# A per-sample scale moved from ScalarE and VectorE to GpSimd, between the scatters of a mixture-of-experts router

## The chip, the cores and the metric

One Trainium2 chip, one core. The metric is the device time of one execution in microseconds.

## What is computed

A feed-forward block with a style-conditioned convolution in front of it, added to its input. For 128 samples of 32 channels and 512 positions:

```python
out = x
for i, typ in enumerate(('same', 'upsample', 'same', 'downsample')):
    out = _layer(out, style, weights[i], biases[i], mod_w[i], mod_b[i], typ)
# in _layer: s = style @ mw.T + mb; weight = SCALE * w * s[:, None, :, None]
#            weight *= rsqrt(sum(weight**2) + EPS);  a 3-tap convolution per sample (and a blur)
# then, with the rows of out (4096 tokens of 512 values) as tokens x:
scores = sigmoid(x @ gate_w.T) + bias          # 16 experts
topk_w, topk_idx = top_k(scores, 4);  topk_w /= sum(topk_w)
z = silu(x @ Wg[e].T) * (x @ Wu[e].T)          # per expert, 256 wide
y = sum over the 4 experts of (z * weight) @ Wd[e].T
y = y + (silu(x @ Sg.T) * (x @ Su.T)) @ Sd.T   # shared expert
return input + y
```

Instead of scaling the weights of the first layer by s, the kernel scales that layer's input: every element of sample b is multiplied by s[channel, b].

## The kernel before

Products are made in float32 accuracy from pairs: each operand is a rounded part (hi, type float32r) and the remainder (lo), and TensorE adds hi*hi, hi*lo and lo*hi.

**Two stages.** The convolution stage works on G = 32 groups of NB = 4 samples, 128 tokens each. `body(g)` runs, on every engine, layer 0 of group g+1, layers 1 and 2 of group g, layer 3 of group g-1, and the routing scores and the shared expert of group g-2. The expert stage behind it takes the routed tokens in jobs of 256, gathers their rows, and adds the outputs into the result. Bodies 0 to 4 and 29 on are written out; bodies 5 to 28 are a loop of ROUNDS - 1 = 6 passes of R = 4 bodies, in which pass `it` has the bodies 4*it+5 to 4*it+8 (u = 0 to 3).

**The first layer's input.** SyncE loads group g+3 into one of two buffers `xraw` in body g (L347), after the group that used the buffer has been read. ScalarE's `first_in(g+2)` in body g makes the hi part, `x0_hi = copy(s * xraw)`, with four instructions of 128x130 (L520), since each sample has its own scale. VectorE's `first_in` makes the lo part, `xraw * s - x0_hi`, in four more (L709). TensorE wants them at the start of body g+1 (layer 0 of group g+2). On ScalarE, `first_in` is followed in order by the evacuation of the first half of layer 2 (L526), by the copy of the transposed z of the shared expert (`zt_hi`, L582), for which TensorE's down projection waits, and by the evacuation of the second half. VectorE makes `zt_lo` (L907) after it has split the first half of layer 2. In the next body ScalarE evacuates layers 0 and 1 (L526) and then turns to `xt_hi` (L560), VectorE to `xt_lo` (L890).

**The routing.** VectorE makes the routing of four groups at once: `choose` in u = 0, `mark` in u = 1 (writes `entry`, token and weight), `settle` and `places` in u = 2, at whose end, the end of body 4*it+7, `place_ready` is sent. GpSimd then scatters the entries into `lists` in device memory: `scatter(home, r, ...)` issues four indirect transfers (L399) for group r of the four. `home` is the buffer of `place` and `entry`: 0 and 1 for the single groups at the end, 2 in the loop, 3 for the last four groups. Apart from constants at the start, GpSimd does nothing else until the expert stage.

**Counting semaphores.** `x2_ready` and `x3_ready` rise by 4 in each body: body g has sent its last when they stand at 4*(g+1). `x_loaded0` and `x_loaded1` rise by 16 for each load.

Of the kernel before, what the change touches and what calls it, by code (L numbers as in the profile page):

```python
# [17 lines left out]
def mk_adaln_ffn(nc, x, xq, styleT, taps, placed_taps, small, modT, gateT, Wup, Wdn, Sup, Sdn, out):  # L18
# [37 lines left out]
    with ExitStack() as ctx:  # L56
# [10 lines left out]
        def sem(name):  # L67
# [95 lines left out]
        col_i = sb("col_i", [P, R, TOPK], I32)  # L163
        place = sb("place", [P, 4, R, TOPK], I32)
        entry = sb("entry", [P, 4, R, TOPK, 2])

# [26 lines left out]
                 "raw_loaded w_hi w_lo fill_written "  # L193
                 "x_loaded0 x_loaded1  base_loaded0 base_loaded1 x0_hi x0_lo "
                 "l0_done l1_done l2_done l3_done t1_ready t2_ready t3_ready h_ready "
# [178 lines left out]
        def _(pool):  # L374
# [11 lines left out]
                               pattern=[[1, P]], channel_multiplier=-1).then_inc(S["iota_done"], 1)  # L386

            pool.wait_ge(S["fill_written"], 16 * 2)

# [6 lines left out]
            def scatter(home, r, done):  # L396
                land(pool)
                for k in range(TOPK):
                    pool.indirect_dma_start(  # L399
                        out=lists, out_offset=bass.IndirectOffsetOnAxis(ap=place[:, home, r, k:k + 1], axis=0),  # L400
                        in_=entry[:, home, r, k, :], in_offset=None).then_inc(S[done], 16)


            with pool.Fori(0, ROUNDS - 1) as it:
                pool.wait_ge(S["place_ready"], it + 1)
                for r in range(R):
                    if r == 1 or r == R - 1:
                        pool.wait_ge(S["x2_ready"], it * (4 * R) + 4 * (R + 4 + r // 2) + 4)
                    scatter(2, r, "scattered")
            pool.wait_ge(S["place_ready"], ROUNDS)  # L410
            scatter(3, 0, "scattered")
            for r in range(R):
                if r:
                    scatter(3, r, "scattered")
                pool.wait_ge(S["place_ready"], ROUNDS + r + 1)
                scatter(r % 2, 0, f"scattered{r % 2}")
# [76 lines left out]
        def _(act):  # L493
# [20 lines left out]

            def first_in(g, par, k):

                act.wait_ge(S[f"x_loaded{par}"], 16 * (k + 1))
                land(act)
                for b in range(NB):
                    r = act.activation(x0[0][:, b], xraw[:, par, b], ACT.Copy, scale=s[:, 0, bass.ds(g * NB + b, 1)])  # L520
                r.then_inc(S["x0_hi"], 1)

# [14 lines left out]
            def body(g, it, u):  # L537
# [38 lines left out]
                if within(g, 0, G - 2):  # L576
                    act.wait_ge(S["l0_done"], g + 2)
                    first_in(g + 2, odd, half(g, it, u, -2))
                for ph in range(2):
# [13 lines left out]
            act.wait_ge(S["s_ready"], 1)  # L593
            first_in(0, 0, 0)

# [5 lines left out]
            for n in range(2, 4):  # L601
                act.wait_ge(S["mixed_ready"], n - 1)
                matrix_hi(n)
            first_in(1, 1, 0)
            act.wait_ge(S["gate_loaded"], 16)
# [55 lines left out]
        def _(dve):  # L661
# [44 lines left out]
            def first_in(g, par):  # L706
                dve.wait_ge(S["x0_hi"], g + 1)
                for b in range(NB):
                    r = dve.scalar_tensor_tensor(out=x0[1][:, b], in0=xraw[:, par, b], scalar=s[:, 0, bass.ds(g * NB + b, 1)],  # L709
                                                 in1=x0[0][:, b].bitcast(F32), op0=ALU.mult, op1=ALU.subtract)  # L710
                r.then_inc(S["x0_lo"], 1)

# [133 lines left out]
            def body(g, it, u):  # L846
# [13 lines left out]
                def routing():  # L860
                    if many:
                        places(number, (number - ROUNDS - 1) % 2 if many < R else 3 if early else 2, many)
                    if stage and early and g > LAST:
                        last = g - LAST - 1
                        choose(ROUNDS + last, 1 if last else R)
                        if last:
                            mark((last - 1) % 2, (f"scattered{(last - 1) % 2}", 16 * TOPK) if last > 2 else None, 1)
                        else:
                            mark(3, None, R)
                    elif not early and u == 0:  # L870
# [476 lines left out]
```

## Time and profile before

| | |
|---|---|
| median of 3 runs | 1215.87 us (1214.73 to 1217.88) |
| profiled execution: its time, its span | 1215.87 us, 1214.2 us |
| TensorE busy (matmuls) | 1132.9 us, 93% |
| VectorE, ScalarE, GpSimd busy | 799.9, 517.7, 537.7 us |
| mean granted TensorE clock | 0.969 of full |

The span goes from the first to the last instruction. A granted clock of 1.00 is 2.4 GHz and 0.50 is 1.2 GHz. Matmuls are pipelined, so their durations overlap and the distance between two starts tells more than the duration. PEld is TensorE's loading of weights, DVE is VectorE, ACT is ScalarE, POOL is GpSimd, SPq is the queue of transfers that SyncE issues. Of a wait, "<-" names what it ended with.

### The profile page before, as it was taken

To read this page: it belongs to the slowest core of one execution; us is meant where nothing else is said; L and a number is where in the kernel's file an instruction comes from. 1 tells how busy PE (TensorE), PEld (TensorE's weight loads), DVE (VectorE), ACT (ScalarE), POOL (GpSimd) and SP (SyncE) were. 2 spreads that over 40 slices of the span, in tenths; PEclk is the share of its full clock that TensorE was granted. 3 is DMA by queue.
4 is the path that set the end of the run, shared out by engine and by line. 5 is a ranking of instruction groups with operands and counts; after the bars stand their busy time and mean duration, and the time that the engine had idled before them with its cause. 6 is when DMAs were issued, how large, how long until landed. Compare 5 with 4: busy or idle time off the path is not lost. (4 is left out here: it accounts for less than half of the span.)

```text
span 1214.2 us, 24748 instructions
## 1 busy us (share of the span) xinstructions
PE 1132.9 (93%) x7149; PEld 998.9 (82%) x7150; DVE 799.9 (66%) x2043; ACT 517.7 (43%) x1245; POOL 537.7 (44%) x635
## 2 busy tenths in 40 slices
PE   4999999999999998619999999999999999999995
PEld 2787877778787887419999999999998889999995
DVE  8767777777787877546565655656566665555653
ACT  5766666666666664203232323323233332222321
POOL 1000314140405051645656666565665556665663
PEclk7999999999999999759999999999999999999998
DMA  7765555666655553136677666767667777666664
GB/s 234 185 156 149 146 139 145 148 146 148 146 144 143 143 130 88 35 108 146 121 158 118 139 137 113 158 118 147 125 111 197 156 157 126 112 110 111 109 119 69
DMA packets 140377, 163.58 MB, mean 135 GB/s; under 512 B 31456, under 2 KB 97088, under 8 KB 138816
## 3 DMA queue, kind: packets, MB, share of 16 engines
q0 software_dynamic: 35696, 74.34, 33.9%
q1 hardware_dynamic: 104320, 88.63, 27.3%
q10 hardware_dynamic: 336, 0.32, 0.1%
q8 instruction: 10, 0.16, 0.1%
q14 instruction: 15, 0.12, 0.0%
HBM read 74.58 MB, written 55.18 MB: 107 GB/s over the span
## 5 line engine op out<-in xcount | busy, mean ns | idle before, releaser
L399 POOL DMA_INDIRECT lists<-entry,place x128 | 127.8, 998 | 379.6 <-DVE place L844 328.5
L1247 PE MATMUL bank<-xt_hi,wup_hi 128*128 128x256 f32 x1104 | 278.1, 284 | 1.7 <-issue 1.7
L1247 PE MATMUL bank<-xt_hi,wup_lo 128*128 128x256 f32 x1104 | 278.1, 284 | 0.0
L441 POOL DMA_INDIRECT out_rows<-yb,sid x140 | 226.3, 1616 | 92.3 <-DVE yb L1030 68.3
L1247 PEld LDWEIGHTS bank<-xt_hi,wup_hi 128*128 128x128 f32 x1104 | 212.4, 192 | 5.8 <-issue 3.3
L1247 PEld LDWEIGHTS bank<-xt_hi,wup_lo 128*128 128x128 f32 x1104 | 212.8, 193 | 2.5
L526 ACT ACTIVATE t<-bank,cB,cA 128x256 f32<-128x256 f32 (+1 forms) x384 | 172.1, 534 | 71.1 <-PE bank L221 65.6
L428 POOL DMA_INDIRECT xg<-h_rows,gid x140 | 141.8, 1013 | 123.3 <-PE bank L1225 83.7
L1251 PE MATMUL bank<-xt_lo,wup_hi 128*128 128x256 f32 x1104 | 177.9, 284 | 0.0
L637 ACT ACTIVATE zt_hi<-z 128x256 fp32r<-128x256 f32 x138 | 57.6, 417 | 229.3 <-DVE z L1020 229.3
L1251 PEld LDWEIGHTS bank<-xt_lo,wup_hi 128*128 128x128 f32 x1104 | 152.9, 193 | 0.0
L1030 DVE TENSOR_SCALAR yb<-bank,all_lists 128x512 f32<-128x512 f32 x138 | 99.7, 748 | 80.3 <-DMA out_rows<-yb,sid 46.2
L633 ACT ACTIVATE sg<-bank 128x256 f32<-128x256 f32 x138 | 52.6, 381 | 215.1 <-PE bank L1251 215.0
L1263 PE MATMUL bank<-wdn_hi,zt_hi 128*128 128x512 f32 x276 | 115.1, 417 | 2.5 <-ACT zt_hi L637 2.5
L214 PE MATMUL bank<-x_hi,cwt_hi 128*128 128x512 f32 (+1 forms) x256 | 100.8, 397 | 8.7 <-ACT x_hi L520 6.9
L1265 PE MATMUL bank<-wdn_hi,zt_lo 128*128 128x512 f32 x276 | 108.7, 394 | 0.0
L1263 PE MATMUL bank<-wdn_lo,zt_hi 128*128 128x512 f32 x276 | 107.8, 391 | 0.0
L1020 DVE TENSOR_TENSOR z<-z,bank 128x256 f32<-128x256 f32 x138 | 58.1, 421 | 64.7 <-PE bank L1251 63.2
L704 DVE TENSOR_TENSOR zt_lo<-z,zt_hi 128x256 fp32r<-128x256 f32 x138 | 58.7, 425 | 61.9 <-ACT zt_hi L637 61.9
L214 PE MATMUL bank<-x_hi,cwt_lo 128*128 128x512 f32 (+1 forms) x256 | 98.4, 384 | 0.0
L1001 DVE TENSOR_TENSOR xt_lo<-bank,xt_hi 128x512 fp32r<-128x512 f32 x140 | 90.3, 686 | 11.6 <-ACT xt_hi L620 7.4
L221 PE MATMUL bank<-x_lo,cwt_hi 128*128 128x512 f32 (+2 forms) x384 | 94.5, 353 | 3.3 <-DVE x_lo L709 3.3
(203 smaller groups left out, 2081.5 us busy)
## 6 DMA issues: line engine op xcount, KB each, us to landing
x<-x1p SPq DMA_DIRECT2D x64, 384.0 KB
wraw<-in_Wup SPq DMA_DIRECT2D x11, 1024.0 KB, 7.4
xraw<-in_xq SPq DMA_DIRECT2D x32, 260.0 KB, 2.9
xbase<-in_x SPq DMA_DIRECT2D x32, 256.0 KB, 2.8
h_rows<-hrow SPq DMA_DIRECT2D x128, 64.0 KB
out_rows<-orow SPq DMA_DIRECT2D x32, 256.0 KB, 2.0
x<-x1p SPq DMA_DIRECT2D x64, 127.0 KB
wdraw<-in_Wdn SPq DMA_DIRECT2D x11, 512.0 KB, 9.1
```

Of the source, the lines that this page charges most:

```text
L214: r = pe.matmul(dst, lhs[a if data_moves else 0], rhs[0 if data_moves else a], start=n == 0 and a == 0, stop=False)
L221: r = pe.matmul(dst, lhs[0 if data_moves else 1], rhs[1 if data_moves else 0], start=False, stop=last and n == len(terms) - 1)
L399: pool.indirect_dma_start(out=lists, out_offset=bass.IndirectOffsetOnAxis(ap=place[:, home, r, k:k + 1], axis=0), in_=entry[:, home, r, k, ...
L428: pool.indirect_dma_start(out=xg[:, u, :], out_offset=None, in_=h_rows, in_offset=bass.IndirectOffsetOnAxis(ap=gid[:, u:u + 1], axis=0)).t ...
L441: pool.indirect_dma_start(out=out, out_offset=bass.IndirectOffsetOnAxis(ap=sid[:, u:u + 1], axis=0), in_=yb[:, u, :], in_offset=None, comp ...
L526: r = act.activation(dst[:, n], src[:, n], ACT.Identity, scale=cA[:, l, bass.ds(g * NB + b, 1)], bias=cB[:, l, bass.ds(g * NB + b, 1)])
L1001: dve.tensor_tensor(xt[1][:, u].rearrange("p c t -> p (c t)"), bank[4 + u][:], xt[0][:, u].rearrange("p c t -> p (c t)").bitcast(F32), ALU ...
L1030: dve.tensor_scalar(yb[:, u, :], bank[6 + u][:], all_lists[:, bass.ds(at + u, 1), 1], None, ALU.mult).then_inc(S["b_y"], 1)
L1247: pe.matmul(dst, lhs[a], rhs[0], start=k == 0 and a == 0, stop=False)
L1251: r = pe.matmul(dst, lhs[0], rhs[1], start=False, stop=k == HC - 1)
L1263: pe.matmul(bank[6 + u][:], zt[0][:, u, c, :], wdn[b][a][:, c, :], start=c == 0 and a == 0, stop=False)
L1265: r = pe.matmul(bank[6 + u][:], zt[1][:, u, c, :], wdn[b][0][:, c, :], start=False, stop=c == IC - 1)
```

## The change

GpSimd multiplies `xraw` by the scale in place, one `tensor_tensor` of 128x520 for a group (`scaled`), and sends a new semaphore `xs_ready`. ScalarE's `first_in` waits for that and copies once, VectorE's subtracts once. GpSimd's products stand between its scatters: the first eight groups before the loop, then four in each pass, for groups 4*it+8 to 4*it+11. The scatters' waits are changed, and home 3 is dropped: the last four groups use home 2, with a wait for the scatters of the loop.

```diff
@@ -161,8 +161,8 @@
         key_i = sb("key_i", [P, R, TOPK], I32)
         lane_i = sb("lane_i", [P, R, TOPK], I32)
         col_i = sb("col_i", [P, R, TOPK], I32)
-        place = sb("place", [P, 4, R, TOPK], I32)
-        entry = sb("entry", [P, 4, R, TOPK, 2])
+        place = sb("place", [P, 3, R, TOPK], I32)
+        entry = sb("entry", [P, 3, R, TOPK, 2])
 
         cnt = sb("cnt", [P, E])
         over = sb("over", [P, E, E])
@@ -191,7 +191,7 @@
         names = ("style_loaded taps_loaded placed_loaded0 placed_loaded1 placed_loaded2 bias_loaded gate_loaded iota_done consts_done dve_step mixed_ready pos_ready "
                  "s_psum wts_hi wts_lo dem_psum sqrt_done s_ready s2_ready scales_ready "
                  "raw_loaded w_hi w_lo fill_written "
-                 "x_loaded0 x_loaded1  base_loaded0 base_loaded1 x0_hi x0_lo "
+                 "x_loaded0 x_loaded1 xs_ready base_loaded0 base_loaded1 x0_hi x0_lo "
                  "l0_done l1_done l2_done l3_done t1_ready t2_ready t3_ready h_ready "
                  "x1_ready x1_stacked x2_ready x3_ready xt_t xt_hi xt_lo up_done sg_ready z_ready "
                  "logits_done sig_ready mask_ready prefix_done place_ready zt_t zt_hi zt_lo down_done "
@@ -385,6 +385,16 @@
             pool.affine_select(out=tri[:], in_=tri[:], compare_op=ALU.is_gt, fill=0.0, base=0,
                                pattern=[[1, P]], channel_multiplier=-1).then_inc(S["iota_done"], 1)
 
+            def scaled(g, par, k):
+                pool.wait_ge(S[f"x_loaded{par}"], 16 * (k + 1))
+                land(pool)
+                pool.tensor_tensor(xraw[:, par], xraw[:, par], s[:, 0, bass.ds(g * NB, NB)].rearrange("p (b a) -> p b a", a=1).broadcast_to([P, NB, VP]),
+                                   ALU.mult).then_inc(S["xs_ready"], 1)
+
+            pool.wait_ge(S["s_ready"], 1)
+            for g in range(2):
+                scaled(g, g % 2, g // 2)
+
             pool.wait_ge(S["fill_written"], 16 * 2)
 
             pool.dma_start(h_rows[T + P:T + 2 * P, :], zrow[:]).then_inc(S["scattered"], 16)
@@ -400,18 +410,28 @@
                         out=lists, out_offset=bass.IndirectOffsetOnAxis(ap=place[:, home, r, k:k + 1], axis=0),
                         in_=entry[:, home, r, k, :], in_offset=None).then_inc(S[done], 16)
 
+            for g in range(2, 2 * R):
+                scaled(g, g % 2, g // 2)
 
             with pool.Fori(0, ROUNDS - 1) as it:
-                pool.wait_ge(S["place_ready"], it + 1)
+                coming = lambda r: (it * R + (2 * R + r), r % 2, it * (R // 2) + (2 * R + r) // 2)
                 for r in range(R):
-                    if r == 1 or r == R - 1:
-                        pool.wait_ge(S["x2_ready"], it * (4 * R) + 4 * (R + 4 + r // 2) + 4)
+                    if r == 0:
+                        scaled(*coming(0))
+                        scaled(*coming(1))
+                        pool.wait_ge(S["place_ready"], it + 1)
+                    else:
+                        pool.wait_ge(S["x2_ready" if r == 2 else "x3_ready"], it * (4 * R) + 4 * (R + 3 + r // 2) + 4)
                     scatter(2, r, "scattered")
+                    if r == 1 or r == 2:
+                        scaled(*coming(r + 1))
+            assert (ROUNDS - 1) * R + 2 * R == G
             pool.wait_ge(S["place_ready"], ROUNDS)
-            scatter(3, 0, "scattered")
+            scatter(2, 0, "scattered")
             for r in range(R):
                 if r:
-                    scatter(3, r, "scattered")
+                    pool.wait_ge(*((S["x3_ready"], (LAST + 1 + r) * 4 + 4) if LAST + 1 + r < G else (S["h_ready"], G)))
+                    scatter(2, r, "scattered")
                 pool.wait_ge(S["place_ready"], ROUNDS + r + 1)
                 scatter(r % 2, 0, f"scattered{r % 2}")
 
@@ -512,13 +532,11 @@
             for n in range(2):
                 matrix_hi(n)
 
-            def first_in(g, par, k):
-
-                act.wait_ge(S[f"x_loaded{par}"], 16 * (k + 1))
+            def first_in(g, par):
+
+                act.wait_ge(S["xs_ready"], g + 1)
                 land(act)
-                for b in range(NB):
-                    r = act.activation(x0[0][:, b], xraw[:, par, b], ACT.Copy, scale=s[:, 0, bass.ds(g * NB + b, 1)])
-                r.then_inc(S["x0_hi"], 1)
+                act.activation(x0[0][:], xraw[:, par], ACT.Copy).then_inc(S["x0_hi"], 1)
 
             def evac(g, samples, src, dst, l, done):
 
@@ -575,7 +593,7 @@
                     scores()
                 if within(g, 0, G - 2):
                     act.wait_ge(S["l0_done"], g + 2)
-                    first_in(g + 2, odd, half(g, it, u, -2))
+                    first_in(g + 2, odd)
                 for ph in range(2):
                     if ph == 1 and stage:
                         act.wait_ge(S["zt_t"], g - 1)
@@ -591,7 +609,7 @@
                     scores()
 
             act.wait_ge(S["s_ready"], 1)
-            first_in(0, 0, 0)
+            first_in(0, 0)
 
             act.wait_ge(S["dem_psum"], 1)
             act.activation(dv[:].rearrange("p l g -> p (l g)"), bank[4][:, 0:NL * B], ACT.Sqrt,
@@ -601,7 +619,7 @@
             for n in range(2, 4):
                 act.wait_ge(S["mixed_ready"], n - 1)
                 matrix_hi(n)
-            first_in(1, 1, 0)
+            first_in(1, 1)
             act.wait_ge(S["gate_loaded"], 16)
             act.activation(gwt[:, :, 0, :], gnat[:], ACT.Copy).then_inc(S["wts_hi"], 1)
 
@@ -705,10 +723,7 @@
 
             def first_in(g, par):
                 dve.wait_ge(S["x0_hi"], g + 1)
-                for b in range(NB):
-                    r = dve.scalar_tensor_tensor(out=x0[1][:, b], in0=xraw[:, par, b], scalar=s[:, 0, bass.ds(g * NB + b, 1)],
-                                                 in1=x0[0][:, b].bitcast(F32), op0=ALU.mult, op1=ALU.subtract)
-                r.then_inc(S["x0_lo"], 1)
+                minus(x0[1][:], xraw[:, par], x0[0][:]).then_inc(S["x0_lo"], 1)
 
             for n in range(2):
                 matrix_lo(n)
@@ -859,14 +874,14 @@
 
                 def routing():
                     if many:
-                        places(number, (number - ROUNDS - 1) % 2 if many < R else 3 if early else 2, many)
+                        places(number, 2 if many == R else (number - ROUNDS - 1) % 2, many)
                     if stage and early and g > LAST:
                         last = g - LAST - 1
                         choose(ROUNDS + last, 1 if last else R)
                         if last:
                             mark((last - 1) % 2, (f"scattered{(last - 1) % 2}", 16 * TOPK) if last > 2 else None, 1)
                         else:
-                            mark(3, None, R)
+                            mark(2, ("scattered", 16 * TOPK * R * (ROUNDS - 1) + 16), R)
                     elif not early and u == 0:
                         choose(it + 1, R)
                     elif not early and u == 1:
```

## Rows read from the trace of the kernel before

**Rows 1.** Busy us (count) of PE, PEld, DVE, ACT, POOL; PEclk, DMA, GB/s
```profile
200.00:300.00 100.00, 98.29 (x525) 79.97 (x524) 78.35 (x248) 64.02 (x161) 28.90 (x29) 1.00 0.58 141
```

**Rows 2.** Waits, 60 to 480 us: us in total, times, longest us
```profile
ACT t L526 <- PE bank L221: 56.8, 24, 2.7
...
PE bank L214 <- ACT xt_hi L560: 5.2, 18, 0.3
...
PE bank L221 <- DVE xt_lo L890: 3.0, 2, 1.7
```

**Rows 3.** Timeline of GpSimd, one pass: start us, duration us, instruction, idle before
```profile
195.16 1.16 POOL L399 DMA_INDIRECT lists<-entry,place  x1 [35.52 <-DVE place L844]
...
204.47 0.97 POOL L399 DMA_INDIRECT lists<-entry,place  x1 [0.30 <-issue]
205.74 0.97 POOL L399 DMA_INDIRECT lists<-entry,place  x1 [0.30 <-issue]
```

**Rows 4.** Timeline of GpSimd, first scatter of the last pass
```profile
429.98 1.16 POOL L399 DMA_INDIRECT lists<-entry,place  x1 [35.49 <-DVE place L844]
```

**Rows 5.** Timeline of ScalarE in the same body as rows 3
```profile
199.89 0.38 ACT L573 ACTIVATE sg<-bank 128x256 f32<-128x256 f32 x1 [1.84 <-PE bank L221]
200.17 1.28 ACT L520 ACTIVATE x_hi<-xraw,s 128x130 fp32r<-128x130 f32 x4
201.54 1.02 ACT L526 ACTIVATE t<-bank,cB,cA 128x256 f32<-128x256 f32 x2
203.33 0.38 ACT L582 ACTIVATE zt_hi<-bank 128x256 fp32r<-128x256 f32 x1 [0.77 <-PE bank L1078]
```

**Rows 6.** Timeline of VectorE in the same body
```profile
201.60 1.15 DVE L709 SCALAR_TENSOR_TENSOR x_lo<-xraw,s,x_hi 128x130 fp32r<-128x130 f32 x4 [0.41 <-ACT x_hi L520]
...
203.97 0.42 DVE L907 TENSOR_TENSOR zt_lo<-bank,zt_hi 128x256 fp32r<-128x256 f32 x1
```

**Rows 7.** Groups by form: count, busy us, mean ns of one, idle before
```profile
L704 DVE TENSOR_TENSOR x_lo<-t,x_hi 128x512 fp32r<-128x512 f32 x115 | 79.7, 693 | 3.3
...
L560 ACT ACTIVATE xt_hi<-bank 128x512 fp32r<-128x512 f32 x29 | 18.3, 632 | 0.0
...
L383 POOL TENSOR_SCALAR_AFFINE_SELECT ident<-ident 128x128 f32<-128x128 f32 x1 | 0.3, 292 | 0.2 <-POOL ones L381 0.2
```

**Rows 8.** Timeline of ScalarE in the body of rows 4
```profile
434.99 1.28 ACT L520 ACTIVATE x_hi<-xraw,s 128x130 fp32r<-128x130 f32 x4
```

**Rows 9.** Timeline of SyncE's queue in the body of rows 3
```profile
202.18 0.37 SPq L347 DMA_DIRECT2D xraw<-in_xq  x1
```

**Rows 10.** Transfers by line: count, KB each, median us from issue to landing
```profile
xraw<-in_xq SPq DMA_DIRECT2D x32, 260.0 KB, 2.9
```

**Rows 11.** Timeline of TensorE in the body of rows 3
```profile
203.83 0.26 PE L1194 MATMUL bank<-gwt,xt_hi 128*128 128x32 f32 x1
...
203.94 0.48 PE L214 MATMUL bank<-wdn_hi,zt_hi 128*128 128x512 f32 x1
...
204.95 0.62 PE L221 MATMUL bank<-wdn_hi,zt_lo 128*128 128x512 f32 x2
```

**Rows 12.** Busy time where the granted clock changes (columns of rows 1)
```profile
14.00:16.00 2.00, 0.00 (x0) 0.00 (x0) 1.40 (x4) 0.99 (x4) 0.00 (x0) 1.00 1.06 416
16.00:18.00 2.00, 0.00 (x0) 0.00 (x0) 1.90 (x5) 0.00 (x0) 0.10 (x1) 0.59 0.51 162
496.00:498.00 2.00, 1.20 (x4) 0.67 (x4) 1.54 (x12) 0.38 (x1) 1.42 (x2) 0.91 0.03 1
506.00:508.00 2.00, 2.00 (x7) 1.57 (x6) 0.00 (x0) 0.00 (x0) 1.39 (x3) 0.53 0.01 1
```

**Rows 13.** Timeline of TensorE at half clock, 503 to 506 us
```profile
503.14 0.77 PE L214 MATMUL bank<-wup_hi,xt_hi 128*128 128x512 f32 x1 [0.74 <-ACT xt_hi L560]
...
505.41 0.63 PE L214 MATMUL bank<-wup_lo,xt_hi 128*128 128x512 f32 x1
505.83 0.63 PE L214 MATMUL bank<-wup_hi,xt_hi 128*128 128x512 f32 x1
```

## The prediction

> **What bounds the kernel now.** I read the busy time by stretch first. In a stretch out of the middle of the convolution stage (60 to 480 us) TensorE is busy 98.29 of 100 us at the full granted clock, VectorE 78.35, ScalarE 64.02 and GpSimd 28.90 [rows 1]. So the stage goes at TensorE's pace, and of VectorE and ScalarE only a wait that reaches TensorE can cost or give anything. The waits of the same stage say which do: TensorE waits for ScalarE's xt_hi 18 times, 0.3 us at most, and for VectorE's xt_lo twice [rows 2]. All of TensorE's gaps are 1.7 us in 100. The expert stage behind 540 us has no line of the change in it; it only starts later or earlier.
>
> Then I read GpSimd by its timeline, because the change gives it work on a path that it was not on. In each pass of the loop it issues four scatters of four indirect transfers each. In one pass the first of 16 starts at 195.16, the eighth at 204.47, the ninth at 205.74 [rows 3]: 1.27 us apiece, 5.1 us for the four of one r, 10.58 us from the first start to the point where something else can follow the eighth. The passes are alike: four passes later the first starts at 429.98 [rows 4], so a pass is (429.98 - 195.16) / 4 = 58.7 us and a group 14.68 us. The loop has six (ROUNDS - 1). All of them wait for place_ready, which the DVE sends at the end of body 4*it+7.
>
> **The change part by part.**
>
> *The scale moves to GpSimd.* ScalarE's four L520 of 128x130 (1.28 us together) become one copy of 128x520, VectorE's four L709 (1.15 us) one subtraction [rows 5, 6]. A 128x512 copy of ScalarE takes 632 ns and a 128x512 subtraction 693 ns [rows 7], so I put 0.62 us for the copy and 0.70 us for the subtraction. That frees 0.66 us of ScalarE and 0.45 us of VectorE in each group. On TensorE it is worth nothing: the evacuation behind L520 starts at 201.54 and its output is wanted late, the next that TensorE wants is zt_hi at 203.33, which ScalarE had been waiting 0.77 us for z's transposes to begin [rows 5]; and the waits for xt_hi and xt_lo start from TensorE's own layer 0, for which ScalarE idles, up to 2.7 us, before it works on [rows 2]; time freed ahead of that idle only makes the idle longer.
>
> *The product itself.* The trace has no wide two-input operation on GpSimd. From below, it is no faster than VectorE's 0.69 us for 128x512. From above, the affine select of 128x128 takes 292 ns with one input [rows 7]; one of 520 elements, with nothing taken off for the fixed part, would be 292 * 520 / 128 = 1.19 us, and twice that for two inputs 2.4 us. I take 1.2 us, since of the two rows the affine select is GpSimd's own and its fixed part about makes up for the second input, and keep 0.7 and 2.4. The Trainium skill (GPSIMD Engine Reference, section 3, Performance versus the Vector engine) has a two-input add of 2048 float32 at 4497 ns against VectorE's 2293 ns; by it 520 elements are an estimated 1.14 us, which no row of this trace shows, and the sum would be less by 0.4 us.
>
> *Where it stands in GpSimd's order.* This decides. In the new loop GpSimd waits for place_ready (end of body 4*it+7), issues r = 0, waits for x3_ready 16*it+32, which is body 4*it+7's own x3 and so has passed before place_ready, issues r = 1, and only then calls scaled(coming(2)), the product for group 4*it+10. ScalarE wants that group in body 4*it+8, in the same body in which the scatters run. The old L520 for it starts at 200.17, 5.01 us after the first scatter at 195.16 [rows 3, 5]; in the last pass 434.99 - 429.98 = 5.01 us as well [rows 4, 8]. The product can begin only 10.58 us after the first scatter. Its data is no cause: the load issued at 202.18 in this body is already that of the next group, 4*it+11, and lands in 2.9 us [rows 9, 10], so that of group 4*it+10 was there a body earlier.
>
> The other three products of a pass are in time. Groups 4*it+8 and 4*it+9 come ahead of the place_ready wait, and are done about 1.5 us after their loads land, 8 us before use. Group 4*it+11 comes after r = 2, at some 205.74 + 1.2 + 0.3 + 5.1 = 212.3 and done by 213.6, wanted a body after 200.17 at 214.9, plus whatever the stall has added. So one product in four is late.
>
> *What a late product costs.* In times of the pass at 195: product starts 205.74, ends 206.94; ScalarE's copy starts 207.04 instead of 200.17 and ends 207.66. Queued behind it on ScalarE are L526 (1.02 us) and then L582 zt_hi (0.38 us) [rows 5]: zt_hi starts about 208.6 instead of 203.33, ends 208.98. TensorE's first product with zt_hi starts at 203.94 with nothing idle ahead of it, 0.23 us after the end of zt_hi (203.33 + 0.38) [rows 5, 11]; now it starts no later than that behind zt_hi, I say 0.15 us, at 209.1. That is a stall of 5.2 us. Next late is zt_lo: VectorE has x0_lo by 208.4, gets the first half from L526 at 208.7, and from there to zt_lo it has 203.97 - (201.60 + 1.15) = 1.22 us and 0.42 us for L907 itself [rows 6], so 210.3, where TensorE at full clock wants it at 209.1 + 204.95 - 203.94 = 210.1 [rows 11]: 0.2 us more, 5.4 us in all. VectorE is then 210.3 - 204.4 = 5.9 us behind its old times and TensorE 5.4; I let VectorE's waits of the rest of the body take the 0.5 us. The next group's chain on ScalarE starts from TensorE's layer 0 again, and a stage that TensorE bounds gives nothing back. With 0.7 us for the product it is 4.9 us, with 2.4 us it is 6.6 us.
>
> *The clock.* The granted clock is full from 14 to 16 us with TensorE idle and falls at about 16.4 us (0.59 on average from 16 to 18); near 497.6 us it falls in a stretch in which TensorE is busy 1.20 of 2 us [rows 12]. The second says that a gap of 5.2 us is more than enough. It comes back at about 507.9 us, in a run of matmuls that began at 503.14 [rows 12, 13], 4.8 us of work at half. Matmuls of 512 columns follow each other by 0.42 us at half and by (204.95 - 203.94) / 4 = 0.25 us at full [rows 11, 13]; each us worked at half loses 0.4 us. I take 4 us at half behind each stall, since part of the way back may lie in the stall: 1.6 us, of which 0.2 us cover the wait for zt_lo. Bounds: 0, and 4.8 * 0.4 = 1.9 us.
>
> *Startup, waits and homes.* At the start the sqrt on ScalarE comes behind the first product and copy: 1.2 + 0.1 + 0.62 against 1.28 us, 0.6 us later; VectorE's 0.45 us shorter second subtraction gives most back, so +0.2 us, bounds -0.3 and +1.5. Home 3 becomes home 2 with a wait on the sixth pass's scatters: these end in body 28, the wait is at the end of body 29, so nothing. The new waits in the last rounds name x3_ready and h_ready of bodies that end before the place_ready ahead of them: nothing.
>
> *The sum.* (5.4 + 1.6 - 0.2) = 6.8 us a pass, six passes: 40.8 us, plus 0.2: 41 us. The profiled execution took 1215.87 us for a span of 1214.2, and its time is also the median of the runs: 1215.9 + 41 = 1257 us.
>
> **The rivals.**
>
> A. *The clock holds through the stall.* Then 6 * 5.4 + 0.2 = 33 us: 1249 us. For it: at 16.4 us it fell at least 2.4 us into an idle time, and the stall is not much longer than that. Against it: the drop near 497.6. Chance 0.13.
>
> B. *GpSimd and VectorE hold each other up.* The products of groups 4*it+8 and 4*it+9 run beside VectorE's busy half of the body, and behind it lies routing work, after which VectorE starts the chain to xt_lo that TensorE already waits for [rows 2]. If VectorE stood for the whole 1.2 us less the 0.45 us that it saves, 12 bodies would lose 0.75 us: 9 us on top, 1266 us. No row shows an arithmetic operation of GpSimd beside VectorE here. The Trainium skill (GPSIMD Engine Reference, section 1, row "SBUF interfaces" of its table) says the two share them and contend when VectorE has two SBUF inputs, as x_lo has. Chance 0.12.
>
> C. *Nothing is late.* If the eight scatters are issued in far less time, or ScalarE's later work takes it up, the product is hidden: 1216 us. Against it are the 1.27 us apiece, the same in every pass. Chance 0.07.
>
> D. *Faster.* If the product came in time, and ScalarE's and VectorE's freed time did reach the waits for xt_hi and xt_lo, TensorE could gain its gaps, 1.7% of 430 us, 7 us: 1209 us. It decides only when product and scatters fit into the 5.01 us. Chance 0.05.
>
> The forecast itself has 0.63. Its own range goes from the short product with 1 us at half (4.9 + 0.4, six times: 32 us) to the long one with 4.8 us at half (6.6 + 1.9 - 0.2, six times: 50 us): 1248 to 1266 us. What can be told from no change is about 0.3%, 3.6 us. Slower are the forecast, A and B: 0.88; same is C, 0.07; faster is D, 0.05. The range leaves out C and D and takes A and B in: 1242 to 1270 us.
>
> **What would show it.** Right: in each of six bodies GpSimd's new product starts right behind the eighth scatter, ScalarE waits some 7 us ahead of its copy for it, TensorE has one gap of about 5 us ending at zt_hi, and the clock is at half behind it; the other bodies keep 14.68 us. Copy and subtraction are one each of some 0.62 and 0.70 us. Wrong: bodies of even length, six gaps of another size, VectorE operations stretched where the product runs (B), or full clock behind the gap (A). I would be wrong most of all if the scatters were quicker beside the new code, or the product took several us.

## The result

| | before | after |
|---|---|---|
| median, us | 1216.57 (1214.73 to 1217.88, 4 runs) | 1262.57 (1261.3 to 1268.32, 4 runs) |
| span of the profiled execution, us | 1214.2 | 1261.3 |
| mean granted TensorE clock | 0.969 | 0.963 |

The ratio is 1.0389 [1.0354, 1.0423]: the change costs 46 us, where 41 were forecast. The forecast place and mechanism are there, but they make up some 35 us of the 46. The rest comes from a second mechanism, which the prediction had only as a rival.

**The passes.** GpSimd's timeline after the change, the second pass of the loop and the start of the last (start us, duration us, instruction, idle before):

```profile
206.88 1.29 POOL L409 DMA_INDIRECT lists<-entry,place  x1 [19.09 <-DVE place L859]
...
216.11 0.97 POOL L409 DMA_INDIRECT lists<-entry,place  x1 [0.30 <-issue]
217.11 1.06 POOL L391 TENSOR_TENSOR xraw<-xraw,s 128x520 f32<-128x520 f32 x1
218.34 1.00 POOL L409 DMA_INDIRECT lists<-entry,place  x1 [0.17 <-issue]
...
470.74 1.33 POOL L409 DMA_INDIRECT lists<-entry,place  x1 [19.07 <-DVE place L859]
```

The product for group 4*it+10 stands behind the eighth scatter, 217.11 - 206.88 = 10.23 us after the first (10.58 were forecast; it follows without the 0.3 us between scatters), and takes 1.06 us. A pass is (470.74 - 206.88) / 4 = 65.97 us against 58.7 before [rows 3, 4]; over all of the loop it is 66.05 us, 7.3 us more. From the loop's first scatter to the first of the last four groups the six passes take 43.9 us more than before; the loop's first scatter itself starts 4.0 us later, and what is behind the loop is 0.8 us shorter. That adds up to the 47.1 us between the two spans.

**The stall.** ScalarE, then TensorE in that body, answering to rows 5 and 11:

```profile
211.75 0.38 ACT L591 ACTIVATE sg<-bank 128x256 f32<-128x256 f32 x1 [1.82 <-PE bank L221]
218.30 0.64 ACT L539 ACTIVATE x_hi<-xraw 128x520 fp32r<-128x520 f32 x1 [6.17 <-POOL xraw L391]
218.84 1.00 ACT L544 ACTIVATE t<-bank,cB,cA 128x256 f32<-128x256 f32 x2
219.74 0.38 ACT L600 ACTIVATE zt_hi<-bank 128x256 fp32r<-128x256 f32 x1
```

```profile
215.67 0.26 PE L1209 MATMUL bank<-gwt,xt_hi 128*128 128x32 f32 x1
220.17 0.80 PE L214 MATMUL bank<-wdn_hi,zt_hi 128*128 128x512 f32 x1 [4.24 <-ACT zt_hi L600]
220.76 0.63 PE L214 MATMUL bank<-wdn_lo,zt_hi 128*128 128x512 f32 x1
221.19 0.63 PE L214 MATMUL bank<-wdn_hi,zt_hi 128*128 128x512 f32 x1
```

The copy waits 6.17 us for GpSimd, `zt_hi` comes behind it, and TensorE stands between two starts that were 0.11 us apart before [rows 11] and are 4.50 us apart now: a stall of 4.4 us. Behind it the matmuls follow each other by 0.43 us, at half clock.

**The clock.** Granted clock where it falls and comes back, in the second and the third pass (busy us and count of PE, PEld, DVE, ACT, POOL; PEclk, DMA, GB/s):

```profile
219.50:220.00 0.50, 0.00 (x0) 0.00 (x0) 0.23 (x2) 0.50 (x2) 0.35 (x1) 1.00 0.03 1
220.00:220.50 0.50, 0.33 (x1) 0.33 (x2) 0.46 (x2) 0.50 (x3) 0.50 (x1) 0.52 0.02 1
...
223.00:223.50 0.50, 0.50 (x3) 0.41 (x2) 0.50 (x1) 0.00 (x0) 0.48 (x2) 0.57 0.00 0
223.50:224.00 0.50, 0.50 (x4) 0.40 (x3) 0.50 (x1) 0.00 (x0) 0.50 (x1) 1.00 0.05 2
...
289.00:291.00 2.00, 2.00 (x6) 1.58 (x5) 1.96 (x4) 0.00 (x0) 1.07 (x1) 0.50 0.01 1
```

It is half from the first work behind the stall, in all six passes. The work done at half clock lasts 4.7, 3.3, 5.8, 4.2, 3.1 and 5.6 us, 4.4 on average. At 0.43 us a matmul where full clock has some 0.235, each us of it loses 0.45 us: 2.0 us a pass. Stall and clock are 6.4 of the 7.3 us.

**The waits and the middle of the stage.** Waits from 60 to 520 us (us in total, times, longest us), then the stretch of rows 1:

```profile
ACT x_hi L539 <- POOL xraw L391: 37.1, 6, 6.3
...
PE bank L214 <- ACT zt_hi L600: 25.5, 6, 4.3
...
PE bank L221 <- DVE xt_lo L905: 6.7, 12, 1.8
```

```profile
200.00:300.00 100.00, 89.05 (x443) 71.55 (x442) 68.15 (x185) 50.16 (x119) 39.06 (x38) 0.95 0.50 123
```

25.5 us of stall in six gaps are new. So are most of the waits for `xt_lo`: there were two before the change, 3.0 us together [rows 2], and there are 12 now. They are no effect of the stall, since a kernel that has the stall alone has two again (below); they come from what follows.

**GpSimd beside VectorE.** Three products of a pass, the first two in bodies without any stall, and the VectorE instructions that meet them:

```profile
172.01 1.05 POOL L391 TENSOR_TENSOR xraw<-xraw,s 128x520 f32<-128x520 f32 x1 [7.60 <-DMA xraw<-in_xq]
186.73 1.05 POOL L391 TENSOR_TENSOR xraw<-xraw,s 128x520 f32<-128x520 f32 x1 [13.66 <-DMA xraw<-in_xq]
...
223.28 1.07 POOL L391 TENSOR_TENSOR xraw<-xraw,s 128x520 f32<-128x520 f32 x1
```

```profile
172.19 0.90 DVE L722 TENSOR_TENSOR x_lo<-t3f,x_hi 64x4 fp32r<-64x4 f32 x1
...
186.74 1.07 DVE L939 CAST x_hi<-t3f 64x4 fp32r<-64x4 f32 x1
...
222.79 1.60 DVE L722 TENSOR_TENSOR x_lo<-t3f,x_hi 64x4 fp32r<-64x4 f32 x1
```

The subtraction of 64x4 takes 0.16 us where no product runs, the cast 0.17. Here one ends at 173.09, the product at 173.06, and the other at 187.81, its product at 187.78. The third, the longest, ends at 224.39, its product at 224.35. VectorE stands until GpSimd is through. The reverse is seen at the start of the kernel, where the product itself is stretched:

```profile
28.55 2.69 POOL L391 TENSOR_TENSOR xraw<-xraw,s 128x520 f32<-128x520 f32 x1 [8.59 <-DMA xraw<-in_xq]
```

It takes 2.69 us there against 1.05 alone. The Trainium skill (SBUF — State Buffer, section "SBUF: two separate sides") says that a VectorE instruction with two inputs in SBUF and a GpSimd instruction that reads SBUF contend for a shared pair of ports, which is an exclusive lock: whoever starts first has it for the whole instruction and the other is blocked. The subtraction has two such inputs, and the ends 0.03 us apart agree with the block. The order is not as plain: the third subtraction starts 0.49 us ahead of the recorded start of its product, behind a scatter of GpSimd, and is held to the product's end all the same. The cast has one input and is held just as long; why it is, no run here tells.

### The profile page after: what moved, and what is told of

Same layout as the page of the kernel before. It is cut to its first block and busy times, and to the rows that moved or that the text cites. A ratio compares the mean times of both kernels' runs of the same rounds, so it can differ in the third digit from the quotient of the medians.

```text
span 1261.3 us, 24476 instructions
## 1 busy us (share of the span) xinstructions
PE 1146.1 (91%) x7149; PEld 1008.8 (80%) x7150; DVE 805.2 (64%) x1947; ACT 495.3 (39%) x1149; POOL 576.1 (46%) x667
## 5 line engine op out<-in xcount | busy, mean ns | idle before, releaser
L391 POOL TENSOR_TENSOR xraw<-xraw,s 128x520 f32<-128x520 f32 x32 | 37.1, 1158 | 205.7 <-DMA xraw<-in_xq 199.5
L214 PE MATMUL bank<-x_hi,cwt_hi 128*128 128x512 f32 (+1 forms) x256 | 103.4, 408 | 9.0 <-ACT x_hi L539 7.2
L722 DVE TENSOR_TENSOR zt_lo<-z,zt_hi 128x256 fp32r<-128x256 f32 x138 | 58.7, 425 | 61.8 <-ACT zt_hi L655 61.8
L1240 PE MATMUL bank<-ident,xg 128*128 128x128 f32 x560 | 74.6, 276 | 25.5 <-issue 20.7
```

Source lines behind the costliest of these rows:

```text
L214: r = pe.matmul(dst, lhs[a if data_moves else 0], rhs[0 if data_moves else a], start=n == 0 and a == 0, stop=False)
L1240: r = pe.transpose(bank[4 + u][:, P * c:P * c + P], xg[:, u, P * c:P * c + P], ident[:])
```

## The experiments

Two theories stood against each other for the 46 us: all of it is the late place of one product in four (the forecast), or a part of it is the products themselves, wherever they stand. Every time below is a median; the kernel before, measured beside each, took 1216.35 to 1216.49 us. The diffs are against the changed kernel unless said.

**The late place alone.** The kernel before, whose scales stay on ScalarE and VectorE; GpSimd only clears a small tile behind the eighth scatter, and ScalarE waits for that ahead of `first_in` in the last body of a pass:

```diff
                     scatter(2, r, "scattered")
+                    if r == 1:
+                        pool.memset(token[:], 0.0).then_inc(S["late"], 1)
...
                     act.wait_ge(S["l0_done"], g + 2)
+                    if u == R - 1:
+                        act.wait_ge(S["late"], it + 1)
```

> The kernel before, with ScalarE's four scaled copies and VectorE's four scaled subtractions as they were and no product on GpSimd: in body 4*it+8 alone ScalarE's first_in also waits for a small memset of GpSimd that stands behind r = 1. Theory of the late place: ScalarE starts its copies 5.4 us late and TensorE has six gaps of about 4.2 us at zt_hi, with 2 us lost at half clock behind each: 1216.5 + 6 * 6.5 = 1255 us, with the start as in the kernel before. Rival, the product itself (its 1.1 us and its meeting with VectorE): this kernel has none, so it stays below 1230 us.

Measured: 1251.81 us, ratio 1.0283 [1.0266, 1.03]. Its waits from 60 to 520 us:

```profile
ACT x_hi L523 <- POOL token L412: 32.3, 6, 5.5
...
PE bank L215 <- ACT zt_hi L587: 24.5, 6, 4.2
...
PE bank L222 <- DVE xt_lo L895: 2.9, 2, 1.6
```

Six gaps of some 4.1 us, the clock falls in all six passes, and a pass is 64.81 us. The waits for `xt_lo` are two, as before the change. With no product in it at all the late order costs 35.4 us. That is the larger part of the 46, and it isn't all.

**The product ahead of the wait.** The product for group 4*it+10 is issued ahead of the wait for `place_ready`, that for 4*it+11 behind r = 1:

```diff
                         scaled(*coming(1))
+                        scaled(*coming(2))
                         pool.wait_ge(S["place_ready"], it + 1)
...
-                    if r == 1 or r == 2:
-                        scaled(*coming(r + 1))
+                    if r == 1:
+                        scaled(*coming(3))
```

> The changed kernel with the product for group 4*it+10 moved ahead of the wait for place_ready (order: three products, wait, r = 0, r = 1, fourth product, r = 2, r = 3). Nothing is taken out. Theory of the late place: the six gaps at zt_hi (4.2 to 4.3 us each in the trace) and the half clock behind each (3.1 to 5.8 us of work) go, about 6 * 6.5 = 39 us, and the time is 1222 to 1226 us, with what the start loses (4 us at the first scatter) still there. Rival, the product itself: GpSimd's arithmetic beside VectorE and ScalarE costs wherever it stands, so more than half of the 46 us stays and the time is above 1240 us.

Measured: 1227.94 us, ratio 1.0095 [1.0078, 1.0112]. The six gaps are gone and 34.6 us with them. Still 11.5 us stay, 2 more than the top of what was expected. TensorE's wait for `xt_lo` from 60 to 470 us, and the stretch of rows 1:

```profile
PE bank L221 <- DVE xt_lo L906: 8.0, 16, 0.7
```

```profile
200.00:300.00 100.00, 95.33 (x499) 76.59 (x497) 76.13 (x214) 57.51 (x136) 39.00 (x38) 1.00 0.58 145
```

The clock is full, no wait is longer than 0.7 us, and a pass is 60.32 us, 1.6 more than before. Small waits for VectorE make it: TensorE waits for `xt_lo` three times a pass, some 0.2, 0.6 and 0.7 us, where it waited for none in the loop before. One of them, from the product at 241.46 us on, VectorE first and then TensorE:

```profile
241.57 1.23 DVE L941 CAST x_hi<-t 128x512 fp32r<-128x512 f32 x1
```

```profile
250.45 1.20 PE L221 MATMUL bank<-wup_hi,xt_lo 128*128 128x512 f32 x4 [0.59 <-DVE xt_lo L906]
```

The cast takes 0.43 us where no product runs. From it to the end of `xt_lo` VectorE has no idle time, so its 0.8 us of delay stand ahead of `xt_lo`, and TensorE waits 0.59 us for that. The two kernels, order alone +35.4 and everything but the late order +11.5, add up to 46.9 us for a measured 46.0: the two costs are additive, and the late order's own price is some 35 us.

**How long a gap takes the clock down.** The product two scatters earlier, between the second and the third transfer of r = 1:

```diff
                 for k in range(TOPK):
+                    if k == 2 and between is not None:
+                        scaled(*between)
```

> The changed kernel with the product for group 4*it+10 behind the sixth scatter of a pass instead of the eighth: it is 2.55 us earlier, so the gap at zt_hi shrinks from 4.5 to about 2.0 us. It prices the clock apart from the stall. If the half clock goes with the gap (2.0 us too short for it), a pass is 60.3 + 2.0 = 62.3 us and the time 1227.9 + 12 = 1240 us; if it stays at half for 4.4 us of work behind the shorter gap too, 2 us more in each pass and 1252 us.

Measured: 1246.4 us, ratio 1.0242 [1.0225, 1.0259], between the two figures. TensorE's wait for `zt_hi` from 60 to 520 us, then the stretch behind each of the six gaps, with the granted clock after the five busy times:

```profile
PE bank L214 <- ACT zt_hi L602: 10.2, 6, 1.8
```

```profile
151.00:155.00 4.00, 3.99 (x11) 2.75 (x10) 3.64 (x11) 0.54 (x2) 3.08 (x4) 0.57 0.02 1
215.00:219.00 4.00, 3.83 (x17) 2.80 (x17) 2.92 (x10) 1.11 (x4) 3.08 (x4) 1.00 0.02 1
277.00:281.00 4.00, 3.84 (x10) 2.70 (x11) 3.62 (x12) 1.02 (x3) 3.09 (x4) 0.60 0.02 1
341.00:345.00 4.00, 3.82 (x16) 2.62 (x15) 3.35 (x11) 0.93 (x3) 3.02 (x3) 1.00 0.02 1
404.00:408.00 4.00, 4.00 (x12) 2.91 (x11) 3.53 (x11) 0.42 (x1) 3.02 (x4) 0.57 0.02 1
468.00:472.00 4.00, 3.82 (x19) 3.03 (x19) 2.88 (x10) 1.42 (x5) 3.08 (x4) 1.00 0.02 1
```

The clock is 0.57 to 0.60 behind three gaps of 1.7 to 1.8 us and full behind the other three. With gaps of 4.1 to 4.3 us, in the changed kernel and in the late order alone, it fell in all twelve. So the stall is what costs, with the clock as a surcharge that the shorter gap sometimes escapes.

**The product between r = 0 and r = 1.** A third place for it, behind the first four scatters. The product for group 4*it+11 stays behind r = 2, as in the changed kernel; the kernel with the product ahead of the wait had it behind r = 1:

```diff
-                    if r == 1 or r == 2:
-                        scaled(*coming(r + 1))
+                    if r == 0 or r == 2:
+                        scaled(*coming(3 if r else 2))
```

> The changed kernel with the product for group 4*it+10 behind r = 0 instead of r = 1. Theory of the late place: it then starts some 5.1 us after the first scatter where ScalarE wants it 5.0 us after, so ScalarE's copy is 1.1 us late, and since its copy is 0.65 us shorter and it idles 0.77 us ahead of zt_hi, TensorE waits for nothing: the same time as with the product ahead of the wait, within 2 us, and no gap at zt_hi over 0.3 us. Rival, each place among the scatters costs by its distance: half of the lateness is left and the time is 1235 to 1245 us.

Measured: 1234.89 us, ratio 1.0146 [1.0121, 1.017]; 7 us above the place ahead of the wait, where the same within 2 us was expected. ScalarE's wait for the product from 60 to 470 us, then VectorE and TensorE where the other product, that for group 4*it+11, runs (from 220.21 us, for 1.06 us):

```profile
ACT x_hi L539 <- POOL xraw L391: 6.6, 6, 1.2
```

```profile
219.98 1.32 DVE L897 TENSOR_TENSOR t<-t,edge 128x4 f32<-128x4 f32 x1
```

```profile
223.15 1.19 PE L221 MATMUL bank<-wup_hi,xt_lo 128*128 128x512 f32 x4 [1.11 <-DVE xt_lo L905]
```

The product is 1.1 us late for ScalarE, as expected, and TensorE has no gap at `zt_hi`. The other product is what costs. It holds a VectorE instruction of 128x4 just ahead of `xt_lo`, which takes 1.32 us for 0.16, and TensorE waits 1.1 to 1.2 us there in all six passes; at the place behind r = 1 the largest of its three waits is 0.7. A pass is 60.87 us instead of 60.32. Of the 6.0 us between the two profiled executions, 4.2 lie in the six passes and 0.9 each ahead of the loop and behind it. The parts outside the loop are no effect that can be told from chance: the loop of the late order alone, with nothing changed ahead of it, starts 1.0 us later than that of the kernel before.

**The products without any use of them.** The kernel before, to which GpSimd's products are added at the times of the load, at the places of the kernel that issues them ahead of the wait. They have 128x512 elements of other tiles and nobody reads them; VectorE waits once behind the stage for the last of them, which is done by then. Nothing is taken from ScalarE and VectorE:

```diff
+            def product(g, par, k):
+                pool.wait_ge(S[f"x_loaded{par}"], 16 * (k + 1))
...
+                pool.tensor_tensor(spread..., zrow..., s...broadcast..., ALU.mult).then_inc(S["late"], 1)
...
+                for r in range(3):
+                    product(*coming(r))
                 pool.wait_ge(S["place_ready"], it + 1)
```

> The kernel before with one product of 128x512 float32 on GpSimd for each group, at the times of the loads and never late, written to a tile that nobody reads; ScalarE and VectorE keep their own scaling. It prices the meeting of GpSimd and VectorE alone. Theory of the late place: VectorE operations of two inputs are stretched by up to 1 us where they meet it, but only the start and the bodies with routing pass that on: 0 to 8 us, 1217 to 1225 us. Rival, the product itself: over 1230 us.

Measured: 1237.52 us, ratio 1.0169 [1.0151, 1.0187], above what the forecast's theory allowed. Nothing in the stage waits for these products, and they cost 21 us, 7.9 of them ahead of the loop's first scatter (144.32 for 136.45 us). Two of its groups, 60 to 520 us:

```profile
L393 POOL TENSOR_TENSOR spread<-zrow,s 128x512 f32<-128x512 f32 x27 | 37.2, 1378 | 224.3 <-DMA xraw<-in_xq 224.2
...
L942 DVE CAST x_hi<-t3f 64x4 fp32r<-64x4 f32 x30 | 22.6, 754 | 1.0
```

A cast of 64x4 takes 754 ns on average. The 21 us are more than the 11.5 us of the kernel whose products stand at the same places. Two reasons offer themselves, and this run doesn't separate them: VectorE still has its four scaled subtractions, and these products take longer (1378 ns).

**The products in VectorE's idle time** (the gated kernel). In each body VectorE waits some 1.7 us for ScalarE's `sg` behind `xt_lo`. This kernel holds each product (from group 4 on) back until `xt_lo` is sent, so that it falls into that wait:

```diff
             def scaled(g, par, k):
                 pool.wait_ge(S[f"x_loaded{par}"], 16 * (k + 1))
+                if not (isinstance(g, int) and g < 4):
+                    pool.wait_ge(S["xt_lo"], g - 3)
...
                         pool.wait_ge(S["place_ready"], it + 1)
+                        scaled(*coming(2))
...
-                    if r == 1 or r == 2:
-                        scaled(*coming(r + 1))
+                    if r == 1:
+                        scaled(*coming(3))
```

> The changed kernel with each product from group 4 on held until VectorE has sent xt_lo of the same body, where VectorE idles 1.7 us for sg; the product for group 4*it+10 stands behind the wait for place_ready and ahead of r = 0, so that all four of a pass lie in that idle time. GpSimd does the same work. Contention theory (the 1.65 us that a pass of the kernel with the product ahead of the wait loses, 60.35 against 58.7 us, is VectorE held up by the product, passed on through xt_lo): VectorE's operations have their old durations, a pass is 58.7 to 59.0 us and the time 1218 to 1222 us, with what the start loses. Rival, the merged copy and subtraction themselves or the waits on xs_ready cost it: 60.3 us a pass and 1228 us as before.

Measured: 1220.9 us, ratio 1.0039 [1.0025, 1.0053], as expected. Below are the timelines of one body, its product on GpSimd and the VectorE instructions around it, and then the stretch of rows 1:

```profile
189.17 1.05 POOL L393 TENSOR_TENSOR xraw<-xraw,s 128x520 f32<-128x520 f32 x1 [13.52 <-DVE xt_lo L908]
```

```profile
188.22 0.68 DVE L908 TENSOR_TENSOR xt_lo<-bank,xt_hi 128x512 fp32r<-128x512 f32 x1
190.61 0.42 DVE L913 TENSOR_TENSOR z<-sg,bank 128x256 f32<-128x256 f32 x1 [1.70 <-ACT sg L594]
```

```profile
200.00:300.00 100.00, 98.15 (x516) 79.70 (x515) 74.12 (x221) 57.97 (x137) 39.87 (x39) 1.00 0.60 143
```

The product lies between the two, where VectorE waits, and TensorE is busy 98.15 of 100 us, for 98.29 before [rows 1]. The same 128x520 products are in the loop, GpSimd is as busy as after the change, and a pass is 58.47 us (58.71 before). The groups show what the collisions were. First the casts of 128x512, 60 to 470 us, of the kernel with the product ahead of the wait; then three groups of the kernel of this experiment:

```profile
L941 DVE CAST x_hi<-t 128x512 fp32r<-128x512 f32 x56 | 32.7, 584 | 1.3
```

```profile
L393 POOL TENSOR_TENSOR xraw<-xraw,s 128x520 f32<-128x520 f32 x27 | 28.4, 1052 | 253.0 <-DVE xt_lo L908 234.1 <-issue 18.9
...
L943 DVE CAST x_hi<-t 128x512 fp32r<-128x512 f32 x56 | 23.9, 427 | 1.3
...
L725 DVE TENSOR_TENSOR x_lo<-t3f,x_hi 64x4 fp32r<-64x4 f32 x28 | 4.6, 165 | 1.0
```

The cast goes back to 427 ns, which it took before the change too, the small subtraction to 165 ns. In the changed kernel, 60 to 520 us, the latter took:

```profile
L722 DVE TENSOR_TENSOR x_lo<-t3f,x_hi 64x4 fp32r<-64x4 f32 x29 | 19.5, 673 | 1.0
```

That is half a us a body on average for a subtraction that has next to nothing to do; in a pass of the changed kernel it is 1.60 us in one body, 0.90 to 0.98 in another, and 0.16 in the other two, in one of which the cast is held instead. So the forecast's theory is incomplete: the products cost what they collide with, and the same products in VectorE's wait cost a body nothing.

**The first products.** The kernel with the product ahead of the wait, in which the first six groups are scaled by ScalarE and VectorE as before:

```diff
-            for g in range(2, 2 * R):
+            for g in range(6, 2 * R):
...
+                if isinstance(g, int) and g < 6:
+                    for b in range(NB):
+                        r = act.activation(x0[0][:, b], xraw[:, par, b], ACT.Copy, scale=s[:, 0, bass.ds(g * NB + b, 1)])
```

> The kernel with the product ahead of the wait (1227.9 us), and the first six groups scaled in the old way on ScalarE and VectorE, with no product on GpSimd for them. The first scatter of the loop stood at 136.5 us in the kernel before and at 142.0 in that one. If the start's loss comes from the products of the first groups (late in the chain of the first copy, and in the way of a VectorE that the start depends on), the first scatter comes back to 137 or 138 us and the time is 1222 to 1224 us. If it comes from the one copy and one subtraction, or from another order on the DMA queues, it stays at 141 us or more and 1227 us.

Measured: 1225.56 us, ratio 1.0073 [1.0056, 1.009], between the two figures. It is 2.4 us less, but the loop's first scatter starts at 141.88 us against 142.01, not at 137 to 138. So the products of the first six groups cost some 2.4 us, and the shift of the loop's start (136.45 us before the change) isn't theirs. What makes it is not explained; 2.5 us of it are given back behind the loop. The same edit on the gated kernel:

> The gated kernel with the first six groups scaled in the old way: both losses taken out at once. By the contention theory nothing is left of the loss: 1215 to 1218 us, and ScalarE's 0.65 us and VectorE's 0.45 us that are freed in each group buy nothing, because TensorE bounds the stage. If freed time did reach TensorE's waits, it would be faster than the kernel before, 1209 to 1213 us.

Measured: 1218.23 us, ratio 1.0017 [1.0007, 1.0026]: 2.7 us less, and 0.2 us above what was expected. Each of the two differences alone is hardly clear of the intervals; they agree.

**The dropped home.** The last, with home 3 for the last four groups, as before the change:

```diff
-                            mark(2, ("scattered", 16 * TOPK * R * (ROUNDS - 1) + 16), R)
+                            mark(3, None, R)
```

> The gated kernel with the first six groups scaled in the old way, and with home 3 back for the last four groups. In the trace of the gated kernel VectorE waited 1.95 us at its mark of body 29 for the scatters of the last pass, which the gate has made later, and TensorE 3.7 us at xt_lo behind it where the kernel before waits 1.7 us. With a home of its own the mark waits for nothing: TensorE's wait at that place is back to about 1.7 us, and the time falls by 2 us to 1215 to 1217 us. If the freed 0.65 us of ScalarE and 0.45 us of VectorE in a group are worth anything, it is the 0.2 us by which a pass was shorter (58.5 against 58.7 us), 1 us in all: no difference from the kernel before that can be told, or 0.1% faster. Rival, the second home was not what cost it: it stays at 1218 us.

Measured: 1215.63 us over 12 runs, against 1216.35 over 17 of before; ratio 0.9996 [0.9986, 1.0005], the same within what can be told. What the home's wait did is in the gated kernel, VectorE ahead of its copy into `entry` and TensorE behind it:

```profile
465.73 0.17 DVE L835 COPY entry<-tok 128x16 f32<-128x16 f32 x1 [1.97 <-DMA lists<-entry,place]
```

```profile
470.43 1.27 PE L221 MATMUL bank<-wup_hi,xt_lo 128*128 128x512 f32 x4 [3.90 <-DVE xt_lo L908]
```

In the changed kernel the same copy starts at 507.24 us with no wait ahead of it. The reused home costs 2.6 us only where the products hold back the sixth pass's scatters.

## Why the forecast was right or wrong

The kernels form a ladder from the changed one to before: the late place 34.6 us, the collisions in the passes 7.0 + 2.6 = 9.6 us (the 2.6 that the home's wait took in the gated order belong to what the gate gave), the start 2.7 us, and what is left -0.7 us. Together 46.2 us, for a measured 46.0. Counted by the starts of the scatters instead, the six passes of the kernel with the product ahead of the wait lose 8.3 us, so the 9.6 hold to about a us.

- **The scale moves to GpSimd: right in size and in worth.** The copy takes 0.64 us and the subtraction 0.69 (0.62 and 0.70 were taken). With four instructions made one on both engines and nothing in their way, the last kernel runs in 1215.63 us: no gain that can be told from nothing.
- **The product alone: right, a little long.** 1.05 us where 1.2 was taken. By the Trainium skill (GPSIMD Engine Reference, section 3, Performance versus the Vector engine) it was an estimated 1.14 us, the nearer of the two.
- **Its place: right.** 10.23 us behind the first scatter, for 10.58. The other three products of a pass were in time.
- **The stall: too large.** 4.4 us, for 5.4. Product, its start without an issue gap and `zt_hi` each came a little earlier than taken (copy to `zt_hi` 1.44 us instead of about 1.56), and TensorE's own time had moved back with the pass: its last matmul ahead of the gap starts 8.79 us after the first scatter, where it was 203.83 - 195.16 = 8.67 us before. TensorE starts 0.05 us behind the end of `zt_hi`, not 0.15, and the 0.2 us for `zt_lo` did not come.
- **The clock: too small.** 2.0 us a pass, for 1.6 - 0.2. The mean time at half was near what was taken (4.4 for 4 us), but two passes had 5.6 and 5.8, and full clock was a matmul every 0.235 us, not 0.25, so a us at half loses 0.45. Stall and clock together are 6.4 us, for 6.8. The late place costs 35 us by two independent kernels, for 40.8. They lie below 6 * 6.4 = 38 us. In the late order alone the six passes take 36.7 us more and what is behind them 1.5 us less. In the changed kernel VectorE idles, up to 6.0 us, while the late product runs, so that it escapes the collision that it has in its earlier place; how much of the 3 us that is was not measured.
- **The collisions: priced at nothing, and that is the step that failed.** The part-by-part working gave the product a price on GpSimd alone and set it "in time" in three bodies of four. What it did to VectorE beside it stood only under rival B, as 9 us with a chance of 0.12. The rival's mechanism happened beside the forecast, not instead of it, and its size was near: 9.6 us. Its argument, that VectorE's delay reaches TensorE through `xt_lo`, is in the waits too. That the size was near is in part luck: the rival counted two products of a pass at 0.75 us each, and the trace has a third that meets VectorE, that for group 4*it+11, with the longest hold of all (1.60 us), while only a part of each hold reaches TensorE.
- **Startup: +0.2, for 2.4 to 2.7 us**, beyond its bound of 1.5. The sum counted ScalarE and VectorE instructions; a product stretched to 2.69 us beside VectorE was not in it. The loop itself starts 4.0 us later, and a part of that is unexplained.
- **Waits and homes: nothing, right** in this kernel; with a later order of the scatters it isn't.

So 1257 lies only 5.6 us under 1262.57 by luck, for two errors that partly cancel: some 6 us too much for the late place, some 12 too little for collisions and start.

Rival A (the clock holds), C (nothing late) and D (faster) fell: all six passes have the gap and half clock behind it. For D the last kernel is the better witness: it takes the delays away, its pass is 0.2 us shorter than before, and its time is the same within its interval. Of the signs of being wrong that the prediction names, one is there beside the six gaps: VectorE operations stretched where the product runs. Of the places tried, none beat the kernel before by more than its interval.

## What to carry to other kernels

An instruction moved to an idle engine has two prices: where it stands in that engine's order, read from the timeline as the distance from what is queued ahead of it, and what it does to an engine that shares the memory ports with it. For the second, look at the moment at which it starts: a wide GpSimd operation needs a time in which VectorE waits anyhow, and a semaphore that names that time can be worth more than an early start (here 7 us). What the move frees is worth nothing unless the freed engine is what ends a wait of the bounding one.

## What the runs showed of the hardware

- A VectorE instruction of 64x4 grows from 0.16 to 0.90 us (subtraction) and from 0.17 to 1.07 us (cast) beside a 128x520 GpSimd product, and ends within 0.03 us of it; one that starts 0.49 us ahead of the product takes 1.60. A product that meets VectorE's work takes up to 2.69 us for 1.05.
- With a gap of 1.7 to 1.8 us TensorE's granted clock fell in three of six cases, with one of 4.1 to 4.3 us in all twelve; in the changed kernel it came back after 3.1 to 5.8 us of work.
- Products of 128x512 that no one reads cost 21 us of 1216, though nothing in the stage waits for them.
